# Second feed-forward of a gated two-layer block: distances in a first pass, products in a second, code matrices prepared during the attention before it

## The chip, the cores and the metric

The kernel runs on one core of one Trainium2 chip. The metric is the device time of one execution in microseconds (us), the median of several runs. Everything is float32 outside the first feed-forward.

## The reference, cut to what matters

32 sequences of 64 tokens with 512 features pass through attention, feed-forward, attention, feed-forward; each adds tanh(gate) times its output to x, and each reads a layer norm of x. Only the last step and the norm ahead of it are touched in substance:

```python
        x2 = x.reshape(-1, shape[-1])
        cw = _expand(centroids, codebooks)
        dots = x2 @ cw.T
        mu = jnp.mean(dots, axis=-1, keepdims=True)
        var = jnp.var(dots, axis=-1, keepdims=True)
        dots = (dots - mu) * jax.lax.rsqrt(var + 1e-05) * ln_weight
        soft = jax.nn.softmax(dots, axis=-1)
        m = soft > THRESH
        qmask = jnp.any(m, axis=-1)
        cmask = jnp.any(m, axis=0)
        kmask = jnp.repeat(cmask, CLS)
        W = _expand(codes, codebooks)
        y = x2 @ W.T + bias
        y = y * (qmask[:, None] & kmask[None, :]).astype(y.dtype)
...
    x = x + jnp.tanh(g_ffn[1]) * _L1_ffn_ref(_layernorm(x, axis=-1), L1_ffn_codebooks, L1_ffn_bias, L1_ffn_ln_weight, L1_ffn_codes, L1_ffn_centroids)
```

`x2` is 2048 x 512, `dots` 2048 x 32, `cw` and `W` are looked up in the codebooks by 32 x 32 and 32 x 512 codes, THRESH is 0.5 and CLS 16; `qmask` is one value a token, `cmask` one a cluster over all tokens. The mask by cluster needs the softmax of every token before the first output row can be finished. The products y do not need it.

## The kernel before

x stays in SBUF as 16 tiles of 128 tokens x 512. The kernel is a row of blocks (`nc.Block`), and all engines meet at the end of each block. Within a block each engine runs its own hand-written stream, and semaphores order them. `over_tiles` writes the first and last tiles out and loops over those between, two bodies a pass. "Turn t" below is the body with `it = t`; it may work on tiles t, t-1 and t-2 at once.

**Second attention** (`second_attention`, L1094 on). VectorE (DVE) copies transposed x to `xT` and the row maxima to `nmaxT` (L1364, L1367) at the head of a turn, computes maxima (L1418) at its end, adds the output to x (L1423), and takes the statistics `bn_stats` of the finished tile (L1426). TensorE (PE) waits for `nmaxT` before its score products (L1178, L1182). SyncE (SP) loads the context tile of the next turn (L1150, `ctx`, which PE transposes at L1217); after the last context tile it loads the tables of the second feed-forward (`next_weights.load`, L1451 to L1459): 2 MB of codes and some 0.5 MB of the rest, broadcast to partitions.

**Layer norm** (`layer_norms`, L1021), a block of its own: 16 `bn_aggr` (L1035), a square root on ScalarE (ACT, L1050), six small operations on 128x16 (L1039 to L1045), giving `rstd` and `nmr`.

**Second feed-forward** (`second_ffn`), one block:

1. Preparation. GpSimd (POOL) clears `books` and numbers the codes (L1518, L1520). DVE sorts the codebooks into `books` (L1601), splits them into a high part `bh` and a rest `bl` (L1606, L1610), marks the centroids' codes (`hotc`, L1608). PE forms the centroid matrix `pCW` (L1533), then W in 8 pieces of two products each from `hot[u]`, a 0/1 matrix that DVE makes from the codes (L1625, two buffers) while PE works (L1539, L1540). ACT and DVE copy W out of PSUM as `Wh` and `Wl` (L1577, L1614).
2. Loop over 16 tiles. DVE normalizes (L1619), PE transposes (L1548), ACT copies twice out of PSUM, `xT` and `xh` (L1584, L1585), DVE forms the rest `xl` (L1641). For the tile before, PE computes the distances to the centroids from `xT` (L1560) and the output from `xh` and `xl` in 12 products (L1563, L1564, L1567); DVE copies distances (L1645) and output plus bias into `y` (L1647).
3. Softmax and masks of all tiles at once, one chain of DVE operations on 128x512 (L1654 to L1679) with a square root and an exponential on ACT, and one product with ones on PE (L1571) that counts over tokens.
4. Masking. DVE masks four tiles and POOL twelve (L1687, L1526), DVE multiplies by the token's factor and adds to x (L1690), SP stores each tile (L1512).

Of the kernel before, what the change touches and what calls it, by code (L numbers as in the profile page):

```python
# [5 lines left out]
F32R = mybir.dt.float32r  # L6
# [1082 lines left out]
def second_attention(nc, io, sh, w_in, next_weights):  # L1089
# [8 lines left out]
    with ExitStack() as c:  # L1098
# [41 lines left out]
        out_done, added = sem("out_done"), sem("added")  # L1140
# [12 lines left out]

        @block.gpsimd
        def _(pool):
            pool.memset(VB[:, :, :, :, :, :, :].rearrange("p a b k o e n -> p (a b k o e n)"), 0.0).then_inc(zeroed, 1)
            pool.memset(KB[:, :, :, :, :, :].rearrange("p a b k e s -> p (a b k e s)"), 0.0).then_inc(zeroed, 1)
            pool.wait_ge(gbo_ready, 1)
# [180 lines left out]
        def _(dve):  # L1339
# [20 lines left out]
            def body(it, a, live, past):  # L1360
# [64 lines left out]
                if live(-2):  # L1425
                    dve.bn_stats(sh.stats[:, it - 2, :], sh.x[:, it - 2, :])  # L1426
# [9 lines left out]
VAR_STEPS = 5  # L1436


class SecondFfnWeights:


    def __init__(self, nc, c):
        sb = lambda n, s, dt=F32: c.enter_context(nc.sbuf_tensor("f1_" + n, s, dt))
        self.books = sb("books_in", [P, NU, SUB])
        self.codes, self.cents = sb("codes", [P, NU, D], I32), sb("cents", [P, NU, NCL], I32)
        self.bias, self.lnw = sb("bias", [P, D]), sb("lnw", [P, NCL])
        self.loaded = c.enter_context(nc.semaphore("f1_w_loaded"))
        self.loads = 16 * (1 + 2 * CG + 2)

    def load(self, sp, io):  # L1450
        sp.dma_start(self.books[:, :, :], io["L1_ffn_codebooks"].rearrange("(u c) k s -> (c k) u s", c=CG)).then_inc(self.loaded, 16)  # L1451
# [8 lines left out]


def second_ffn(nc, io, out, sh, w_in):

    with ExitStack() as c:  # L1467
# [3 lines left out]
        books_in, codes, cents, bias, lnw = w_in.books, w_in.codes, w_in.cents, w_in.bias, w_in.lnw  # L1471

        books = sb("books", [P, NU, P])
        code_id, code_idf = sb("code_id", [P, 1], I32), sb("code_idf", [P, 1])

        bh, bl = sb("bh", [P, NU, P], F32R), sb("bl", [P, NU, P], F32R)
        hot = sb("hot", [P, 2, D], F32R)
        hotc = sb("hotc", [P, NU, NCL])

        Wh, Wl, cT = sb("Wh", [P, KD, D], F32R), sb("Wl", [P, KD, D], F32R), sb("cT", [P, KD, NCL])  # L1480
        y = sb("y", [P, N, D])
        xn, xT = sb("xn", [P, 2, D]), sb("xT", [P, 2, KD, P])
        xh, xl = sb("xh", [P, 2, KD, P], F32R), sb("xl", [P, 2, KD, P], F32R)
        dots, cen, z = sb("dots", [P, N, NCL]), sb("cen", [P, N, NCL]), sb("z", [P, N, NCL])
        (mean, var, std, rs, rs2, top, total, kept, keep_t) = (sb(n, [P, N]) for n in ("mean", "var", "std", "rs", "rs2", "top", "total", "kept", "keep_t"))
        used, keep_c = sb("used", [P, NCL]), sb("keep_c", [P, NCL])
        pW = [pb(f"pW{k}", [P, D]) for k in range(2)]
        pCW = pb("pCW", [P, KD, NCL])
        pX = [pb(f"pX{k}", [P, KD, P]) for k in range(2)]
        pDot = [pb(f"pDot{k}", [P, NCL]) for k in range(2)]  # L1490
        zeroed, ids, ids_float, books_ready = sem("zeroed"), sem("ids"), sem("ids_float"), sem("books_ready")
        hot_ready, hotc_ready, expanded, w_high, w_copied, cents_expanded, cents_copied = (
            sem(n) for n in ("hot_ready", "hotc_ready", "expanded", "w_high", "w_copied", "cents_expanded", "cents_copied"))
        xn_ready, turned, x_high, x_low, dots_done, product, dots_used, product_used = (
            sem(n) for n in ("xn_ready", "turned", "x_high", "x_low", "dots_done", "product", "dots_used", "product_used"))
        step, std_ready, z_ready, exp_ready, used_ready, counted = (
            sem(n) for n in ("mask_step", "std_ready", "z_ready", "exp_ready", "used_ready", "counted"))
        cols_ready, masked, masked_pool, finished = (sem(n) for n in ("cols_ready", "masked", "masked_pool", "finished"))
        stored, books_split = sem("stored"), sem("books_split")
        block = c.enter_context(nc.Block())  # L1500
        ON_V = N // 4
        x_out = out.rearrange("(i b) s d -> (b s) i d", b=BPT)

        by_cluster = lambda t: y[:, bass.ds(t, 1), :].rearrange("p a (c n) -> p (a c) n", c=NCL)
        columns = lambda: keep_c[:, :].rearrange("p (c a) -> p c a", a=1).broadcast_to([P, NCL, CLS])

        @block.sync
        def _(sp):
            def body(it, b, live, past):
                if live(0):  # L1510
                    sp.wait_ge(finished, it + 1)
                    sp.dma_start(x_out[:, bass.ds(it, 1), :].rearrange("p a d -> p (a d)"), sh.x[:, it, :]).then_inc(stored, 16)  # L1512
            over_tiles(sp, body, 0, 0)
            sp.wait_ge(stored, 16 * N)

        @block.gpsimd
        def _(pool):
            pool.memset(books[:, :, :], 0.0).then_inc(zeroed, 1)  # L1518
            for q in range(CG):
                pool.iota(code_id[q * CODES:(q + 1) * CODES, :], pattern=[[0, 1]], base=0, channel_multiplier=1).then_inc(ids, 1)  # L1520
                pool.wait_ge(ids, q + 1)
            pool.wait_ge(cols_ready, 1)
            pool.wait_ge(product_used, N)
            with pool.Fori(ON_V, N, 1) as t:  # L1524
                yt = by_cluster(t)
                pool.tensor_tensor(yt, yt, columns(), ALU.mult).then_inc(masked_pool, 1)  # L1526

        @block.tensor
        def _(pe):
            pe.wait_ge(books_ready, 1)  # L1530
            pe.wait_ge(hotc_ready, 1)
            for u in range(NU):
                mm = pe.matmul(pCW[64 * (u % 2):64 * (u % 2) + 64, u // 2, :], books[:, u, 64 * (u % 2):64 * (u % 2) + 64], hotc[:, u, :], start=True, stop=True)  # L1533
            mm.then_inc(cents_expanded, 1)
            for u in range(NU):
                pe.wait_ge(hot_ready, u + 1)
                if u >= 4 and u % 2 == 0:
                    pe.wait_ge(w_copied, u // 2 - 1)
                pe.matmul(pW[u // 2 % 2][:, :], bh[:, u, :], hot[:, u % 2, :], start=(u % 2 == 0), stop=False)  # L1539
                pe.matmul(pW[u // 2 % 2][:, :], bl[:, u, :], hot[:, u % 2, :], start=False, stop=(u % 2 == 1)).then_inc(expanded, 1)  # L1540

            def body(it, b, live, past):
                if live(0):
                    pe.wait_ge(xn_ready, it + 1)
                    if past(0, 2):
                        pe.wait_ge(x_low, it - 1)
                    for k in range(KD):
                        mm = pe.transpose(pX[b][:, k, :], xn[:, b, k * P:(k + 1) * P], sh.ident[:, :])  # L1548
                    mm.then_inc(turned, 1)
                if live(-1):  # L1550
                    o = 1 - b
                    if not past(-1, 1):
                        pe.wait_ge(cents_copied, 1)
                        pe.wait_ge(w_copied, KD)
                    pe.wait_ge(x_high, it)
                    if past(-1, 2):
                        pe.wait_ge(dots_used, it - 2)
                        pe.wait_ge(product_used, it - 2)
                    for k in range(KD):
                        mm = pe.matmul(pDot[o][:, :], xT[:, o, k, :], cT[:, k, :], start=(k == 0), stop=(k == KD - 1))  # L1560
                    mm.then_inc(dots_done, 1)
                    for k in range(KD):
                        pe.matmul(pW[o][:, :], xh[:, o, k, :], Wh[:, k, :], start=(k == 0), stop=False)  # L1563
                        pe.matmul(pW[o][:, :], xh[:, o, k, :], Wl[:, k, :], start=False, stop=False)  # L1564
                    pe.wait_ge(x_low, it)
                    for k in range(KD):
                        mm = pe.matmul(pW[o][:, :], xl[:, o, k, :], Wh[:, k, :], start=False, stop=(k == KD - 1))  # L1567
                    mm.then_inc(product, 1)
            over_tiles(pe, body, 0, 1)
            pe.wait_ge(used_ready, 1)  # L1570
            pe.matmul(pCW[:, 0, :], sh.ones[:, :], used[:, :], start=True, stop=True).then_inc(counted, 1)  # L1571

        @block.scalar
        def _(act):
            for k in range(KD):
# [3 lines left out]
            def body(it, b, live, past):  # L1579
                if live(0):  # L1580
                    act.wait_ge(turned, it + 1)
                    if past(0, 2):
                        act.wait_ge(product, it - 1)
                    act.activation(xT[:, b, :, :], pX[b][:, :, :], ACT.Copy)  # L1584
                    act.activation(xh[:, b, :, :], pX[b][:, :, :], ACT.Copy).then_inc(x_high, 1)  # L1585
            over_tiles(act, body, 0, 0)
# [177 lines left out]
```

## Time and profile before

| | us |
|---|---|
| median of 3 runs (999.68 to 1002.88) | 1000.86 |
| the profiled execution, its own time | 1003.16 |
| its span in the profile | 1001.4 |
| busy in the span: PE / DVE / ACT / POOL | 831.4 / 725.2 / 596.1 / 171.6 |

The span runs from the first to the last instruction. A row of the timeline has start, duration, engine, line, operation, output<-input with its shape, and in brackets how long the engine sat idle before and what ended the wait. Durations of TensorE rows overlap, since matmuls are pipelined; the chain of waits gives the share of each that lies on the path. PEclk is the granted clock of TensorE as a share of 2.4 GHz.

### The profile page before, as it was taken

The page shows a single profiled execution, that of the slowest core. Times are in us where ns is not written, and L with a number is a line of the kernel's source. Part 1 is how long each engine was busy: PE and PEld are TensorE (multiplying, and loading weights), DVE is VectorE, ACT ScalarE, POOL GpSimd, SP SyncE. Part 2 cuts the span into 40 slices and gives each one's busy share as a digit, 9 for nine tenths or more (in the row PEclk, how much of TensorE's full clock was granted, in tenths as well). Part 3 has the DMA queues.
Part 4 walks back from the last instruction along what each step waited for, and adds up shares of the span by engine and source line. Part 5 has one row for each costly group of instructions (what it writes and reads, how often), then busy time and mean ns, then how long its engine had stood idle before and what let it go on. Part 6 is the DMA issues. An engine that isn't in the chain of part 4 may idle for free. (4 is left out here: it accounts for less than half of the span.)

```text
span 1001.4 us, 18177 instructions
## 1 busy us (share of the span) xinstructions
PE 831.4 (83%) x6485; PEld 615.7 (61%) x6500; DVE 725.2 (72%) x1338; ACT 596.1 (60%) x1143; POOL 171.6 (17%) x165
## 2 busy tenths in 40 slices
PE   1468999999999971999995899999999999559940
PEld 0256766766766750555552777787787887448830
DVE  6567777777777777799986577777777776464468
ACT  0975788788788764888884365465555556422210
POOL 5024243243243230000001110010010010000006
PEclk9879999999999985999998799999999999779975
DMA  8600000000000001400000000000000230000004
GB/s 307 222 11 12 22 12 12 21 10 10 21 10 11 2 1 46 84 1 0 0 1 10 22 11 23 11 10 21 11 10 10 49 75 1 1 1 0 0 1 168
DMA packets 20142, 31.42 MB, mean 31 GB/s; under 512 B 5185, under 2 KB 6337, under 8 KB 20097
## 3 DMA queue, kind: packets, MB, share of 16 engines
q1 hardware_dynamic: 19600, 30.76, 10.3%
q8 instruction: 27, 0.44, 0.2%
q14 instruction: 19, 0.15, 0.0%
q10 hardware_dynamic: 336, 0.07, 0.0%
q0 software_dynamic: 160, 0.00, 0.0%
HBM read 26.63 MB, written 4.19 MB: 31 GB/s over the span
## 5 line engine op out<-in xcount | busy, mean ns | idle before, releaser
L678 DVE TENSOR_REDUCE a_nmax<-a_pM 128x8 fp32r<-128x384 f32 x128 | 70.3, 549 | 72.2 <-PE a_pM L501 69.9
L480 POOL TENSOR_TENSOR a_VM<-a_vT,ones 32x544 f32<-32x544 f32 x64 | 87.2, 1362 | 179.0 <-DVE a_vT L717 175.4
L499 PE MATMUL a_pM<-a_KM,a_QD 128*128 128x192 f32 x512 | 114.5, 346 | 1.9 <-PEq L89 1.1
L524 PEld LDWEIGHTS a_pY<-a_ET,a_VM 128*64 128x64 f32 x2176 | 74.1, 141 | 47.7 <-issue 37.5
L499 PEld LDWEIGHTS a_pM<-a_KM,a_QD 128*128 128x128 f32 x512 | 82.5, 190 | 15.6 <-issue 9.0
L575 ACT ACTIVATE a_E<-a_pM 128x384 f32<-128x384 f32 x128 | 62.8, 491 | 43.7 <-PE a_pM L508 42.7
L524 PE MATMUL a_pY<-a_ET,a_VM 128*64 128x48 f32 (+2 forms) x2176 | 87.0, 228 | 0.6 <-ACT a_yraw L600 0.6
L1178 PE MATMUL a_pE<-a_QT,a_KB 128*128 128x256 f32 x256 | 82.2, 403 | 0.5 <-DVE a_nmaxT L1367 0.5
L686 DVE STREAM_TRANSPOSE a_ET<-a_E 128x1024 f32<-128x1024 f32 x64 | 78.2, 1224 | 0.0
L1371 DVE RECIPROCAL a_rec<-a_den 128x512 f32<-128x512 f32 x16 | 53.6, 3353 | 32.9 <-ACT a_den L1300 32.9
L1164 POOL TENSOR_TENSOR x<-x,a_gbo 128x512 f32 (+1 forms) x16 | 25.0, 1564 | 249.9 <-DVE a_xn L1343 247.4
L1182 PE MATMUL a_pE<-a_nmaxT,a_sel 128*128 128x128 f32 x256 | 66.9, 343 | 0.0
L1418 DVE TENSOR_REDUCE a_nmax<-a_pM 128x8 f32<-128x512 f32 x64 | 41.3, 687 | 33.1 <-PE a_pM L1198 32.8
L1245 PEld LDWEIGHTS a_pX<-a_xT,a_wq 128*128 128x128 f32 x512 | 58.4, 192 | 5.8 <-issue 5.8
L696 DVE RECIPROCAL a_rec<-a_den 128x128 f32<-128x128 f32 x64 | 58.7, 924 | 4.4 <-ACT a_den L589 4.4
L508 PE MATMUL a_pM<-a_nmax,a_identR 128*128 128x384 f32 x128 | 59.2, 462 | 2.9 <-DVE a_nmax L678 2.9
L1245 PE MATMUL a_pX<-a_xT,a_wq 128*128 128x128 f32 x512 | 61.3, 278 | 0.0
L1292 ACT ACTIVATE a_E<-a_pE 128x512 f32<-128x512 f32 x64 | 38.0, 594 | 25.9 <-PE a_pE L1182 24.2
L801 PE MATMUL f_pG<-gateT,f_xqT 128*128 128x344 bf16 x256 | 49.2, 315 | 4.8 <-DVE f_inter L886 3.4
L612 ACT ACTIVATE a_QD<-a_pP,a_bias 32x512 f32<-32x512 f32 x60 | 40.8, 680 | 20.3 <-PE a_pP L544 19.6
L1182 PEld LDWEIGHTS a_pE<-a_nmaxT,a_sel 128*128 128x128 f32 x256 | 48.6, 190 | 6.6
L1299 ACT ACTIVATE a_yraw<-a_pY 32x256 f32<-32x256 f32 x128 | 47.6, 372 | 2.7 <-PE a_pY L1192 1.6
(301 smaller groups left out, 1905.2 us busy)
## 6 DMA issues: line engine op xcount, KB each, us to landing
a_ctx<-in_ctx SPq DMA_DIRECT2D x32, 256.0 KB
x<-in_x SPq DMA_DIRECT2D x4, 1024.0 KB, 9.4
out<-x SPq DMA_DIRECT2D x16, 256.0 KB, 2.0
w_raw_down<-in_L_ffn_w_down SPq DMA_DIRECT2D x4, 688.0 KB, 14.1
w_raw_gate<-in_L_ffn_w_gate SPq DMA_DIRECT2D x1, 2560.0 KB, 18.9
w_raw_up<-in_L_ffn_w_up SPq DMA_DIRECT2D x1, 2560.0 KB, 17.4
f_codes<-in_L_ffn_codes SPq DMA_DIRECT2D x4, 512.0 KB, 8.5
a_wq_in<-in_L_xattn_Wq SPq DMA_DIRECT2D x1, 1024.0 KB, 5.7
```

Source lines behind the costliest of these rows:

```text
L480: pool.tensor_tensor(VM[rows, a, :, :, 0, n, :], vT[rows, :, :, :], ones, ALU.mult).then_inc(spread, 1)
L499: pe.matmul(p[:, i, :, :], QD[:, a, t, :, :].rearrange("p n t -> p (n t)"), KM[:, a, :, TB * t:TB * t + W0], start=(i == 0), stop=False, s ...
L508: pe.matmul(pM[m % NBM][:, :, :, :].rearrange("p i r c -> p (i r) c"), identR[:, :], row, start=False, stop=True, skip_group_check=True).t ...
L524: mm = pe.matmul(pY[a][r // 2][rows, lo:hi], VM[:, a, j, r, :, :, :].rearrange("p e n d -> p (e n d)"), ET[:, r, at:at + hi - lo], start=( ...
L575: act.activation(dst, pM[m % NBM][:, :, :, :], ACT.Exp, scale=HD0 ** -0.5).then_inc(exped, 1)
L678: dve.tensor_reduce(nmax[:, m, :], pM[m % NBM][:, :, :, :].rearrange("p i r c -> p (i r) c"), AX.X, ALU.max, negate=True).then_inc(maxed, 1)
L686: dve.transpose(ET[:, :, part], E[:, :, part]).then_inc(flipped, 1)
L696: dve.reciprocal(rec[:, part], den[:, part]).then_inc(inverted, 1)
L1178: pe.matmul(pE[kh][:, j, :], KB[:, a, b, kp, :, :].rearrange("p e s -> p (e s)"), QT[:, a, b, :, :].rearrange("p g s -> p (g s)"), start=T ...
L1182: mm = pe.matmul(pE[kh][:, j, gp * 2 * S:(gp + 1) * 2 * S], sel[:, b, gp, kp, :], nmaxT[:, :], start=False, stop=(gp == 1), skip_group_che ...
L1245: mm = pe.matmul(pX[:, g, :], wq[:, k, g, :], xT[:, k, :], start=(k == 0), stop=(k == KD - 1))
L1371: dve.reciprocal(rec[:, :, :, :], den[:, :, :, :]).then_inc(inverted, 1)
```

## The change

- **Order on SP.** `next_weights.load` is issued ahead of all context tiles of the second attention, not after them. The codes go into SBUF that the first feed-forward's weights held (`sh.f0w`).
- **Preparation moves.** POOL clears and numbers at the start of the second attention (`number`). On DVE, `sort` (8 copies, a cast, `bh`, `bl`, `hotc`) stands at the end of turn 2 of the second attention, and `mark_codes`, all 8 `hot` matrices into 8 buffers, at the end of turn 3, both in the part written out ahead of the loop.
- **Statistics.** 12 `bn_aggr` at the end of turn 14 and one in each of turns 15 to 17; the block `layer_norms` ahead of the second feed-forward goes away, its root and small operations now open the `second_ffn` block. A one-element square root stands ahead of it on ACT, a one-element exponential later.
- **Two passes.** PE first does transposes and distances of all 16 tiles, then the 12 products of each tile into a ring of 7 PSUM banks. `xh` and `xl` are kept for all tiles. No loops; every tile is written out.
- **Softmax** on DVE starts after the last distances, while PE runs the second pass. After tile 3 of that pass PE waits for `used` and does the count.
- **Masking.** One operation a tile applies token and column mask (`scalar_tensor_tensor`), one adds to x; both on DVE, in one stream with the copy of a later tile out of PSUM. POOL masks nothing.

In the last piece `take(t)` waits for `product` and copies the bank plus bias into `y`; `next_weights` is the object that holds the second feed-forward's tables.

```diff
@@ second_attention, SP @@
+            next_weights.load(sp, io)
             over_tiles(sp, body, 0, 0)
-            next_weights.load(sp, io)
@@ second_attention, DVE, end of body @@
-                    dve.bn_stats(sh.stats[:, it - 2, :], sh.x[:, it - 2, :])
+                    dve.wait_ge(added, it - 1)
+                    dve.bn_stats(sh.stats[:, it - 2, :], sh.x[:, it - 2, :]).then_inc(stat_ready, 1)
+                if isinstance(it, int) and it >= N - 2:
+                    dve.wait_ge(stat_ready, it - 2)
+                    for t in range(0 if it == N - 2 else it - 3, it - 2):
+                        dve.bn_aggr(sh.mv[:, t, :], sh.stats[:, t, :])
+                if not past(0, 2):
+                    pass
+                elif not past(0, 3):
+                    next_weights.sort(dve)
+                elif not past(0, 4):
+                    next_weights.mark_codes(dve, range(NU))
@@ second_ffn, PE @@
+            for t in range(N + 1):
+                if t < N:
+                    pe.wait_ge(xn_ready, t + 1)
+                    if t >= 2:
+                        pe.wait_ge(x_low, t - 1)
                     for k in range(KD):
+                        mm = pe.transpose(pX[t % 2][:, k * P:(k + 1) * P], xn[:, t % 2, k * P:(k + 1) * P], sh.ident[:, :])
                     mm.then_inc(turned, 1)
+                if t:
+                    u = t - 1
+                    pe.wait_ge(x_high, t)
+                    if u >= 2:
+                        pe.wait_ge(dots_used, u - 1)
                     for k in range(KD):
+                        mm = pe.matmul(pDot[u % 2][:, 0:NCL], xT[:, u % 2, k, :], cT[:, k, :], start=(k == 0), stop=(k == KD - 1))
+                    mm.then_inc(dots_done, 1)
+            pe.wait_ge(w_copied, KD)
+            pe.wait_ge(x_low, N)
+            for t in range(N):
+                if t == 5:
+                    pe.wait_ge(dots_used, N)
+                if t >= RING:
+                    pe.wait_ge(product_used, t - RING + 1)
+                for n, (a, w) in enumerate(((xh, Wh), (xh, Wl), (xl, Wh))):
+                    for k in range(KD):
+                        mm = pe.matmul(banks[t % RING][:, :], a[:, t, k, :], w[:, k, :], start=(n == 0 and k == 0), stop=(n == 2 and k == KD - 1))
+                mm.then_inc(product, 1)
+                if t == EARLY - 1:
+                    pe.wait_ge(used_ready, 1)
+                    pe.matmul(pCount, sh.ones[:, :], used[:, :], start=True, stop=True).then_inc(counted, 1)
@@ second_ffn, DVE, after the softmax @@
+            def mask(t):
+                dve.wait_ge(product_used, t + 1)
+                if t >= 2:
+                    dve.wait_ge(finished, t - 1)
+                dve.scalar_tensor_tensor(ym[:, t % 2, :].rearrange("p (c n) -> p c n", c=NCL),
+                                         y[:, t % RING, :].rearrange("p (c n) -> p c n", c=NCL), keep_t[:, t:t + 1], columns,
+                                         ALU.mult, ALU.mult).then_inc(masked, 1)
             def finish(t):
+                dve.wait_ge(masked, t + 1)
+                dve.tensor_tensor(sh.x[:, t, :], sh.x[:, t, :], ym[:, t % 2, :], ALU.add).then_inc(finished, 1)
+            for t in range(N + 1):
+                if t < N:
+                    mask(t)
+                if EARLY + t < N:
+                    take(EARLY + t)
+                if t:
+                    finish(t - 1)
```

How the instruction streams change, first on DVE in the second attention, at the end of turn 2 (a piece of the difference; the line numbers are those of the changed kernel, `f_` tensors belong to the second feed-forward):

```order
+L1428 BN_STATS stats<-x 128x6
+L1494 COPY f_books<-f_books_in 32x4x16 x8
+L1496 CAST f_code_idf<-f_code_id 128x1
+L1497 CAST f_bh<-f_books 128x1024
+L1498 TENSOR_TENSOR f_bl<-f_books,f_bh 128x1024
+L1499 TENSOR_SCALAR f_hotc<-f_cents,f_code_idf 128x256
+L1365 COPY a_xT<-a_pX 128x512
+L1368 CAST a_nmaxT<-a_pM 32x128
+L1372 RECIPROCAL a_rec<-a_den 128x512
```

Before, `a_xT` and `a_nmaxT` followed the statistics directly; now the sorting stands between, and one turn later the eight `f_hot` in the same place.

PE in the second feed-forward, before, one tile and the head of the next:

```order
L1548 MATMUL f_pX<-ident,f_xn 128x128 x4
L1560 MATMUL f_pDot<-f_cT,f_xT 128x32 x4
L1563 MATMUL f_pW<-f_Wh,f_xh 128x512
L1564 MATMUL f_pW<-f_Wl,f_xh 128x512
L1567 MATMUL f_pW<-f_Wh,f_xl 128x512 x4
```

and now, where the first pass ends and the second begins:

```order
L1562 MATMUL f_bank<-ident,f0w 128x128 x4
L1570 MATMUL f_bank<-f_cT,f0w 128x32 x8
L1581 MATMUL f_bank<-f_Wh,f_xh 128x512 x4
L1581 MATMUL f_bank<-f_Wl,f_xh 128x512 x4
L1581 MATMUL f_bank<-f_Wh,f_xl 128x512 x4
L1581 MATMUL f_bank<-f_Wh,f_xh 128x512 x4
```

The products stood behind each tile's distances; now they all stand behind the last distances.

DVE at the end of the kernel, from the last copy out of PSUM on:

```order
L1659 TENSOR_TENSOR f0w<-f_bank,f_bias 128x512
L1707 TENSOR_TENSOR x<-x,f0w 128x512
L1701 SCALAR_TENSOR_TENSOR f0w<-f0w,f_keep_t,f_keep_c 128x512
L1707 TENSOR_TENSOR x<-x,f0w 128x512
L1701 SCALAR_TENSOR_TENSOR f0w<-f0w,f_keep_t,f_keep_c 128x512
L1707 TENSOR_TENSOR x<-x,f0w 128x512
L1701 SCALAR_TENSOR_TENSOR f0w<-f0w,f_keep_t,f_keep_c 128x512
L1707 TENSOR_TENSOR x<-x,f0w 128x512
L1701 SCALAR_TENSOR_TENSOR f0w<-f0w,f_keep_t,f_keep_c 128x512
L1707 TENSOR_TENSOR x<-x,f0w 128x512 x2
```

Behind the last product there are eleven DVE operations; before, the softmax, four masks and sixteen additions stood there, and twelve masks on POOL.

## Rows read from the trace of the kernel before

**Rows 1.** Stretches: us, busy PE, PEld, DVE, ACT, POOL, PEclk, DMA, GB/s

```profile
640.00:820.00 180.00, 175.98 (x1141) 141.99 (x1141) 133.89 (x205) 101.18 (x255) 14.06 (x9) 1.00 0.13 28
897.00:962.00 65.00, 65.00 (x378) 55.72 (x376) 29.74 (x61) 16.30 (x30) 0.00 (x0) 1.00 0.00 1
...
975.40:998.30 22.90, 0.00 (x0) 0.00 (x0) 22.88 (x20) 0.00 (x0) 17.41 (x12) 0.50 0.39 146
```

**Rows 2.** Chain of waits: start, us on the path; one W product, one loop tile

```profile
888.60 0.43 PE f_pW L1539
...
900.99 0.44 PE f_pX L1548 x4
901.43 0.81 PE f_pDot L1560 x8
...
905.09 0.44 PE f_pX L1548 x4
```

**Rows 3.** Timeline, last statistics and the layer norm's block

```profile
878.16 0.69 DVE L1426 BATCH_NORM_STATS2 stats<-x 128x6 f32<-128x512 f32 x1
...
880.42 0.31 ACT L1050 ACTIVATE n_std<-n_mv,eps 128x16 f32<-128x16 f32 x1
...
881.89 0.18 DVE L1045 SCALAR_TENSOR_TENSOR nmr_all<-n_mv,rstd_all 128x16 f32<-128x16 f32 x1
```

**Rows 4.** Timeline, preparation of the second feed-forward

```profile
883.55 1.19 DVE L1601 COPY f_books<-f_books_in 32x64 f32<-32x64 f32 x8 [1.48 <-POOL f_books L1518]
...
885.70 1.22 DVE L1610 TENSOR_TENSOR f_bl<-f_books,f_bh 128x1024 fp32r<-128x1024 f32 x1
...
885.93 1.07 PE L1533 MATMUL f_pCW<-f_hotc,f_books 128*64 128x32 f32 x16 [8.60 <-DVE f_hotc L1608]
886.84 0.88 DVE L1625 TENSOR_SCALAR f_hot<-f_codes,f_code_idf 128x512 fp32r<-128x512 int32 x2
...
895.20 0.66 PE L1548 MATMUL f_pX<-ident,f_xn 128*128 128x128 f32 x4 [0.56 <-DVE f_xn L1619]
```

**Rows 5.** Groups by line, 896 to 962: count, busy us, mean ns, idle before

```profile
L1641 DVE TENSOR_TENSOR f_xl<-f_pX,f_xh 128x512 fp32r<-128x512 f32 x16 | 11.1, 692 | 5.5 <-ACT f_xh L1585 5.5
L1584 ACT ACTIVATE f_xT<-f_pX 128x512 f32<-128x512 f32 x16 | 9.6, 598 | 43.2 <-PE f_pX L1548 43.2
...
L1619 DVE TENSOR_SCALAR f_xn<-x,rstd_all,nmr_all 128x512 f32 x10 | 5.4, 541 | 0.1
```

**Rows 6.** Timeline, first softmax operation and the count

```profile
962.74 0.68 DVE L1654 TENSOR_REDUCE f_mean<-f_dots 128x16 f32<-128x512 f32 x1
...
974.45 0.64 PE L1571 MATMUL f_pCW<-f_used,ones 128*128 128x32 f32 x2 [12.35 <-DVE f_used L1678]
```

**Rows 7.** Masks and additions by line: ns min/median/max, first and last start

```profile
L1687 DVE TENSOR_TENSOR f_y<-f_y,f_keep_c x4: 691/1540/1543, 975.4 to 981.9; 128x512 f32 x3, 128x512 f32<-128x512 f32 x1
L1690 DVE SCALAR_TENSOR_TENSOR x<-f_y,f_keep_t,x x16: 737/1539/1542, 977.5 to 997.6; - x15, 128x512 f32<-128x512 f32 x1
```

**Rows 8.** Timeline of the second attention: context transposes, maxima, scores

```profile
564.85 1.06 PE L1217 MATMUL a_pC<-ident,a_ctx 128*128 128x128 f32 x4
...
604.64 0.27 DVE L1367 CAST a_nmaxT<-a_pM 32x128 fp32r<-32x128 f32 x1
...
605.82 0.60 PE L1178 MATMUL a_pE<-a_QT,a_KB 128*128 128x256 f32 x2
```

**Rows 9.** Stretches of the second attention's first turns, columns as in rows 1

```profile
559.30:562.70 3.40, 0.70 (x2) 0.30 (x2) 2.25 (x5) 2.94 (x5) 1.64 (x1) 0.95 0.00 0
562.70:569.10 6.40, 5.81 (x22) 4.84 (x23) 2.92 (x6) 1.88 (x2) 0.00 (x0) 0.50 0.14 41
```

**Rows 10.** SP timeline: first and last of the eleven table loads

```profile
794.75 0.41 SPq L1451 DMA_DIRECT2D f_books_in<-in_L_ffn_codebooks  x1
...
801.80 0.45 SPq L1459 DMA_DIRECT2D f_lnw<-in_L_ffn_ln_weight  x1
```

**Rows 11.** DMA busy tenths, 794 to 815 in 40 equal slices

```profile
DMA  0058995999995899999999999999997100001000
```

More of the change, by code:

```diff
@@ L1459, in load, with number, sort, mark_codes @@
         sp.dma_start(self.lnw[:, :], io["L1_ffn_ln_weight"].rearrange("(a n) -> a n", a=1).broadcast_to([P, NCL])).then_inc(self.loaded, 16)
+    def number(self, pool):
+        pool.memset(self.books[:, :, :], 0.0).then_inc(self.zeroed, 1)
+        for q in range(CG):
+            pool.iota(self.code_id[q * CODES:(q + 1) * CODES, :], pattern=[[0, 1]], base=0, channel_multiplier=1).then_inc(self.ids, 1)
+            pool.wait_ge(self.ids, q + 1)
+    def sort(self, dve):
+        st = Steps(dve, self.step, 0, 0)
+        dve.wait_ge(self.zeroed, 1)
+        dve.wait_ge(self.ids, CG)
+        dve.wait_ge(self.loaded, self.loads)
+        for q in range(CG):
+            rows = slice(q * CODES, (q + 1) * CODES)
+            for half in range(2):
+                at = half * CG * SUB + q * SUB
+                i = dve.tensor_copy(self.books[rows, half::2, at:at + SUB], self.books_in[rows, half::2, :])
+        st.mark(i)
+        st.done(dve.tensor_copy(self.code_idf[:, :], self.code_id[:, :]))
+        st.done(dve.tensor_copy(self.bh[:, :, :], self.books[:, :, :]))
+        st.mark(dve.tensor_tensor(self.bl[:, :, :], self.books[:, :, :], self.bh[:, :, :], ALU.subtract))
+        st.mark(dve.tensor_scalar(self.hotc[:, :, :], self.cents[:, :, :], self.code_idf[:, :], None, ALU.is_equal))
+    def mark_codes(self, dve, us):
+        for u in us:
+            dve.tensor_scalar(self.hot[:, u, :], self.codes[:, u, :], self.code_idf[:, :], None, ALU.is_equal)
 def second_ffn(nc, io, out, sh, w_in):
@@ L1486, in second_ffn @@
         used, keep_c = sb("used", [P, NCL]), sb("keep_c", [P, NCL])
[L1487 to L1493, printed above, removed]
@@ L1494, in second_ffn @@
-        xn_ready, turned, x_high, x_low, dots_done, product, dots_used, product_used = (
-            sem(n) for n in ("xn_ready", "turned", "x_high", "x_low", "dots_done", "product", "dots_used", "product_used"))
+        banks = [pb(f"bank{n}", [P, D]) for n in range(8)]
+        pW, pX, pDot = banks[0:2], banks[3:5], banks[5:7]
+        pCW, pCount = banks[2][:, 0:KD * NCL].rearrange("p (k n) -> p k n", k=KD), banks[7][:, 0:NCL]
+        expanded, w_high, w_copied, cents_expanded, cents_copied = (
+            sem(n) for n in ("expanded", "w_high", "w_copied", "cents_expanded", "cents_copied"))
@@ L1507, in _ @@
         @block.sync
         def _(sp):
[L1509 to L1513, printed above, removed]
-            sp.wait_ge(stored, 16 * N)
[L1516 to L1526, printed above, removed]
+            for t in range(N):
+                sp.wait_ge(finished, t + 1)
+                sp.dma_start(x_out[:, t, :], sh.x[:, t, :]).then_inc(stored, 16)
@@ L1565, in body @@
[L1565 to L1571, printed above, removed]
+            pe.wait_ge(w_copied, KD)
+            pe.wait_ge(x_low, N)
@@ L1573, in _, with high_part @@
         @block.scalar
         def _(act):
-            for k in range(KD):
+            act.activation(warm[:, :], sh.eps[:, :], ACT.Sqrt)
+            act.wait_ge(norm_step, 2)
+            act.activation(t2[:, :], sh.mv[:, :, 1], ACT.Sqrt, bias=sh.eps[:, :]).then_inc(norm_std, 1)
+            def high_part(k):
                 act.wait_ge(expanded, 2 * k + 2)
                 act.activation(Wh[:, k, :], pW[k % 2][:, :], ACT.Copy).then_inc(w_high, 1)
[L1579 to L1585, printed above, removed]
@@ L1651, in _, with take @@
+            take_dots(N - 1)
+            def take(t):
+                dve.wait_ge(product, t + 1)
+                dve.tensor_tensor(y[:, t % RING, :], banks[t % RING][:, :], bias[:, :], ALU.add).then_inc(product_used, 1)
             st = Steps(dve, step, 0, 0)
@@ L1672, in _ @@
             dve.tensor_tensor(cen[:, :, :], dots[:, :, :], over(top), ALU.subtract).then_inc(z_ready, 1)
+            take(0)
             dve.wait_ge(exp_ready, 1)
@@ L1676, in _ @@
             st.done(dve.tensor_tensor(dots[:, :, :], z[:, :, :], over(rs), ALU.is_gt))
+            dve.tensor_reduce(used[:, :], dots[:, :, :].rearrange("p n c -> p c n"), AX.X, ALU.max).then_inc(used_ready, 1)
             st.done(dve.tensor_reduce(kept[:, :], dots[:, :, :], AX.X, ALU.max))
-            dve.tensor_reduce(used[:, :], dots[:, :, :].rearrange("p n c -> p c n"), AX.X, ALU.max).then_inc(used_ready, 1)
             st.done(dve.tensor_scalar(keep_t[:, :], kept[:, :], sh.tanh_g[:, 3:4], None, ALU.mult))
+            for t in range(1, EARLY):
+                take(t)
```

197 lines of the change are left out of this document (85 added, 112 removed).

## The prediction

> **What bounds the kernel now.** I read the stretches first, since whole-kernel shares mix stages. In the second feed-forward's loop TensorE is busy for 65.0 of 65.0 us at the full clock, while VectorE works 29.7 and ScalarE 16.3 [rows 1]: this stage is bound by TensorE. The chain of waits gives its pace: from one tile's transposes at 900.99 to the next ones at 905.09 is 4.10 us, of which transposes take 0.44, distances 0.81 and the 12 products 2.85 [rows 2]. Then TensorE has nothing to do for 13 us but a count: the chain from the first softmax operation (962.74) to the count (974.45) is VectorE's [rows 6]. Masking and adding last from 975.4 to 998.3, with VectorE and GpSimd both at work [rows 1]. On the front side, the last statistics end at 878.85 and the first transposes start at 895.20 [rows 3, 4]; between them lie a block for the norm and the preparation of the tables. So of the last 122.5 us (878.9 to 1001.4) TensorE's loop is 67; the rest, 55, is serial. The change aims at these 55.
>
> **Front side, now 16.35 us.** The new block starts as the norm's block does. The root, which ran at 880.42, comes after a one-element root that I take for 0.25, so it ends at 881.0; the small operations took from there to 882.07 [rows 3], so now 882.35. Two normalizations (0.54 each [rows 5]) end at 883.4, `cT`, a quarter as wide (0.3), and the rests of W's first two quarters (0.69 each, as `xl` in [rows 5]) follow until 885.1. TensorE does not wait for the norm: from 879.2 it forms the centroid matrix (1.1 us [rows 4]) and the first 8 of 16 W products at 0.43 each, the pace of the half clock [rows 2], until 883.7. Products 9 to 12 wait for the first rest of W (884.4), 13 to 16 follow: 887.8. Then the transposes: **8.95 us instead of 16.35, gain 7.4**. At the full clock it would be 1.5 better, with later copies 2 worse.
>
> **First pass.** Per tile, ScalarE has two copies of 0.60, VectorE 0.69 + 0.54 + about 0.2, TensorE 0.44 + 0.81 [rows 2, 5]. None is far ahead, and they wait for each other in a ring over two tiles: distances 0.85, next transposes 0.5, two copies 1.1, handovers 0.15, so 2.6 for two tiles, 1.3 a tile. Bounds are 1.2 (ScalarE alone) and 1.6 (VectorE's full durations and its waits). From 887.8: first tile's transposes and copies until 889.6, ScalarE's two late copies of W until 890.8, second tile 891.9, fourteen more tiles 18.2, two late rests of W on VectorE 1.2, last distances and their copy 1.2: the last distances are in at 912.5.
>
> **Second pass.** 16 tiles of 2.8 are 45 us; bounds 44.2 (192 products at 0.23) and 45.6 (2.85 a tile [rows 2]). The softmax to the count (11.7 [rows 6], less 0.7, since `used` now comes before `kept`) runs beside four tiles, 11.2 us: TensorE waits 0.3 at most. VectorE then has mask, copy and addition, 2.1 us a tile under TensorE's 2.8, and catches up. GpSimd's masks go. The last product ends at 957.8.
>
> **Tail.** Eleven operations are left behind it. The first mask, before GpSimd started, took 691 ns; beside GpSimd the same operation took 1540, and additions 737 alone [rows 7]. GpSimd is silent now, so: one copy 0.69, six additions at 0.69, four masks (two operations in one, as the 737) 0.74, 7.8 in all. A mask that reads three inputs, one of them broadcast, is in no row; its bounds are 0.69 and twice that, 2.8 us more for four. The last addition started at 997.6 and took 0.7 [rows 7], the span ended 3.1 later; this store stays. End of span: 957.8 + 7.8 + 3.1 = 968.7, **gain 32.7** over the stage.
>
> **What the second attention pays.** This stage runs at TensorE's pace too (175.98 of 180 us busy, VectorE 133.89 [rows 1]), and VectorE's new work is put where VectorE is late. At the head of a turn `nmaxT` is done at 604.91 and the scores start at 605.82 [rows 8]: 0.9 us of room. Sorting took from 883.55 to 886.92 [rows 4] and has one more wait, 3.5; eight marks at the 0.41 that two in 0.88 give, 3.3. TensorE thus waits 2.6 and 2.4, **5.0**. Nothing gives it back, because TensorE is the bound; lower bound 0, if VectorE's delay were absorbed, upper 6.8. The twelve `bn_aggr` of turn 14 (0.9, 1.17 for sixteen) just fit in the room. A second price is the clock. After the idle stretch at 559.3 to 562.7, in which TensorE was busy 0.70, the clock was at half for the next 6.4 us [rows 9], which costs 3.2. The new gaps of 2.5 us are of that kind: between 0 and 6.4 for both, I take **2.0**.
> The table loads pass ahead of context tile 1. Issuing takes 7.5 us [rows 10], and the transfers, one context tile among them, were done by some 16 us after 794.7 [rows 11]. Started at 548, context tile 1 lands near 564; its transposes ran at 564.85 [rows 8]. If it overtook the tables, this would cost nothing; if it came last and the landing took its time, up to 2.5. I take **0.5**. The Trainium skill (DMA: Bandwidth & Descriptors, Queues, rings and completion order) says that each DMA engine takes descriptors in ring order, so by it the tile comes last; the term would be nearer 1.5 and the forecast 977. GpSimd's clearing and numbering fit before it is asked for anything.
>
> **Sum.** 32.7 - 5.0 - 2.0 - 0.5 = 25.2 less. Span 1001.4 - 25.2 = 976.2. The profiled execution's own time was 1003.2, so 978.0; the median of the runs is 2.3 below it, and the forecast is 1000.9 - 25.2 = **975.7**. About 0.3% (3 us) is what a measurement tells from no change.
>
> **Rivals.**
> 1. *The attention absorbs it.* If VectorE's 6.8 us disappear in turns 3 and 4 and the clock holds, the gain is 31 to 34: 967 to 970. For it: VectorE is idle a quarter of that stage [rows 1]. Against: its room at this very place is 0.9 [rows 8]. Chance 0.17.
> 2. *The attention pays the clock in full*, or the first pass starves TensorE into it. Both gaps cost 3.2 each, context tile 1 costs 2.5, and the first pass runs at 1.6: gain 25.2 - 4.4 - 2.0 - 4.2 = 14.6, time 986. For it: [rows 9]. Against: the first pass has TensorE at work 1.25 of 1.3 us. Chance 0.18. [...]
> 3. *The second pass runs at half clock* (the other side). If the first pass leaves the clock at half and it does not rise, each product costs 0.43 instead of 0.23, 192 of them 38 us more, time 1014: slower. It decides from some 126 slow products on, 25.2 by 0.20. Against: the same products, back to back, held the full clock for 65 us [rows 1], and after 6.4 us at half, mostly busy, the clock was up again [rows 9]. Chance 0.05.
> 4. *The overlap fails*: TensorE waits for `used` because the last distances come late on a crowded VectorE, or bank release stalls it. The softmax of 12 stays serial: gain 13, time 988. Against: four tiles equal its length, and seven banks reach past that. Chance 0.05.
>
> **Numbers.** Forecast 0.55, rivals 0.17, 0.18, 0.05, 0.05. The range takes the forecast's bounds and most of rivals 1 and 2: 966 to 987, nearly all of 0.85. Faster by over 0.3%: all but rival 3, less a little for its partial forms, 0.94; within 0.3% 0.01; slower 0.05.
>
> **What would show it.** In the second attention, gaps of 2.4 to 2.7 us before scores L1178 in turns 3 and 4, and whether PEclk falls behind them. First transposes 9 us after the last statistics. Distances of 16 tiles in 24 to 25 us, with PEclk at 1.00 from the second tile or so. Products in 45 us without a hole after tile 3. Masks at 0.74, and 7.8 us from the last product to the last addition. The prediction is wrong if the first pass takes over 30 us (then ScalarE or VectorE bounds it in a way that these rows hide), or if the attention loses more than 12.

## The result, and the profile after

The changed kernel takes 993.25 us, the median of 6 runs (990.93 to 994.82), against 1002.28 (999.68 to 1004.38, 6 runs) before, measured side by side: ratio 0.9917, 95% interval 0.9899 to 0.9934. It is faster by 9 us. The forecast was 975.7 with a range of 966 to 987, so the time lies outside the range by 6 us.

| | before | after |
|---|---|---|
| median | 1002.28 | 993.25 |
| the profiled execution, its own time | 1003.16 | 990.93 |
| its span | 1001.4 | 989.2 |
| busy: PE / DVE / ACT / POOL | 831.4 / 725.2 / 596.1 / 171.6 | 851.5 / 722.6 / 595.3 / 155.4 |

The profiled execution of after is the fastest of its six and that of before above its median, so between the profiles the gain is 12.2 us. TensorE is busy for 20 us more than before, though nothing in the change gives it more to do. That is the first hint.

The stretches of after's second feed-forward show where the time is (columns as in rows 1: start and end, length, busy PE, PEld, DVE, ACT, POOL, PEclk, DMA, GB/s):

```profile
895.60:902.20 6.60, 5.40 (x41) 4.50 (x39) 4.04 (x9) 5.10 (x10) 0.00 (x0) 1.00 0.00 0
902.20:933.40 31.20, 31.20 (x154) 31.08 (x154) 15.88 (x39) 13.10 (x25) 0.00 (x0) 0.50 0.01 1
933.40:936.80 3.40, 3.40 (x11) 2.71 (x11) 2.97 (x6) 0.00 (x0) 0.00 (x0) 0.55 0.00 0
936.80:978.80 42.00, 42.00 (x187) 34.55 (x185) 32.55 (x55) 2.43 (x4) 0.00 (x0) 1.00 0.16 60
978.80:989.20 10.40, 0.14 (x1) 0.00 (x0) 7.31 (x11) 0.00 (x0) 0.00 (x0) 0.76 0.43 162
```

The second row is what went wrong. In the first pass TensorE is busy for 31.20 of 31.20 us, without an idle moment, and its granted clock is half all the same. VectorE is busy for 15.9 and ScalarE for 13.1, so neither bounds it. The chain of waits gives the pace of a tile (start, us on the path):

```profile
904.93 0.91 PE f_bank L1562 x4
905.83 1.55 PE f_bank L1570 x8
907.38 0.91 PE f_bank L1562 x4
```

2.45 us a tile, against 0.44 + 0.81 for the same transposes and distances at the full clock [rows 2]. In the second pass the clock comes back within 3.4 us, under the products of 128x512, and stays.

The front side and the end, from the timeline of after:

```profile
887.65 0.69 DVE L1428 BATCH_NORM_STATS2 stats<-x 128x6 f32<-128x512 f32 x1
...
888.73 1.07 PE L1548 MATMUL f_bank<-f_hotc,f_books 128*64 128x32 f32 x16 [1.97 <-PEq L1098]
...
893.62 0.51 PE L1553 MATMUL f_bank<-f_hot,f_bh 128*128 128x512 f32 x1 [0.69 <-DVE f_Wl L1627]
...
895.58 1.04 PE L1562 MATMUL f_bank<-ident,f0w 128*128 128x128 f32 x8
...
978.97 0.69 DVE L1659 TENSOR_TENSOR f0w<-f_bank,f_bias 128x512 f32<-128x512 f32 x1 [0.58 <-PE f_bank L1581]
...
984.75 0.75 DVE L1701 SCALAR_TENSOR_TENSOR f0w<-f0w,f_keep_t,f_keep_c 128x512 f32<-128x512 f32 x1
985.41 1.28 DVE L1707 TENSOR_TENSOR x<-x,f0w 128x512 f32<-128x512 f32 x2
```

Between the last statistics (done at 888.34) and the first transposes lie 7.2 us, where 16.35 lay [rows 3, 4]; product 9 of W waits 0.69 for `Wl`, as the prediction had it. From the last product to the last addition it is 7.8 us, with masks at 0.75.

The second attention, at the heads of turns 1, 3 and 4, answers to [rows 8]:

```profile
565.27 1.12 PE L1218 MATMUL a_pC<-ident,a_ctx 128*128 128x128 f32 x4 [0.55 <-DMA a_ctx<-in_ctx]
...
609.77 0.70 PE L1179 MATMUL a_pE<-a_QT,a_KB 128*128 128x256 f32 x2 [2.52 <-DVE a_nmaxT L1368]
...
627.22 3.24 DVE L1503 TENSOR_SCALAR f_hot<-f0w,f_code_idf 128x512 fp32r<-128x512 int32 x8
...
631.39 0.69 PE L1179 MATMUL a_pE<-a_QT,a_KB 128*128 128x256 f32 x2 [2.24 <-DVE a_nmaxT L1368]
```

The two waits forecast as 2.6 and 2.4 are there with 2.52 and 2.24, and context tile 1 costs TensorE 0.55. For the stage as a whole, the row of the context transposes serves as a ruler in every kernel, since the first and the last stand in turns 0 and 15. Before and after (ns min, median, max; first and last start):

```profile
L1217 PE MATMUL a_pC<-ident,a_ctx x64: 272/273/421, 550.3 to 832.3; 128*128 128x128 f32 x64
```
```profile
L1218 PE MATMUL a_pC<-ident,a_ctx x64: 272/273/476, 549.9 to 840.4; 128*128 128x128 f32 x64
```

282.0 us before, 290.5 after: 8.5 more. Up to the last statistics it is 9.9 more (878.16 - 548.07 against 887.65 - 547.64, from the stage's start), for the clock was at half again in the last turns.

### The profile page after: what moved, and what is told of

Its sections match the earlier page's. It is cut to its first block and busy times, and to the rows that moved or that the text cites. A ratio compares the mean times of both kernels' runs of the same rounds, so it can differ in the third digit from the quotient of the medians.

```text
span 989.2 us, 17937 instructions
## 1 busy us (share of the span) xinstructions
PE 851.5 (86%) x6500; PEld 634.9 (64%) x6500; DVE 722.6 (73%) x1351; ACT 595.3 (60%) x1145; POOL 155.4 (16%) x153
## 5 line engine op out<-in xcount | busy, mean ns | idle before, releaser
L1179 PE MATMUL a_pE<-a_QT,a_KB 128*128 128x256 f32 x256 | 85.1, 415 | 5.3 <-DVE a_nmaxT L1368 5.3
L801 PE MATMUL f_pG<-f0w,f_xqT 128*128 128x344 bf16 x256 | 49.2, 316 | 4.5 <-DVE f_inter L886 3.1
```

Of the source, the lines that this page charges most:

```text
L1179: pe.matmul(pE[kh][:, j, :], KB[:, a, b, kp, :, :].rearrange("p e s -> p (e s)"), QT[:, a, b, :, :].rearrange("p g s -> p (g s)"), start=T ...
```

## The experiments

Two questions were open. Why is TensorE at half clock while it is busy all the time? And does the attention pay for VectorE's work as such, or for its place? In the experiments on the first, "unused product" is a 128x512 product of two matrices that are there anyway, into the one PSUM bank that is free until the count; its result is read by nothing. All experiments are edits of the changed kernel. In the texts "theory A" is, with its numbers, the one that puts the loss on what TensorE executes in the first pass.

### 1. One unused product of 128x512 a tile

```diff
                     mm.then_inc(dots_done, 1)
+                    pe.matmul(banks[7][:, :], bh[:, 0, :], hot[:, 0, :], start=True, stop=True)
```

> The changed kernel with one more 128x512 product a tile in the first pass, behind the distances, into an unused bank; its result is read by nobody. Theory A (the clock is lost to the kind of work: transposes and distances alone, however closely packed, do not hold the full clock, wide products among them do): PEclk near 1.00 all through the first pass, a tile takes 1.5 to 1.6 us instead of 2.45, the pass ends 11 to 13 us earlier, time near 981. Theory B (the clock fell because of gaps at the start of the pass and stays down for another reason): the clock stays at half, each tile costs 0.43 more, time near 1000.

982.62 us, ratio to before 0.9792 (0.9771 to 0.9812). Work was added, and the kernel is 10.6 us faster than the changed one. Four of the five runs lie at 981.0 to 982.9 with a mean clock of 0.943 to 0.948; the fifth, the one that was profiled, took 999.85, and the ratio leaves it out. Its trace tells why:

```profile
890.00:904.50 14.50, 12.07 (x75) 9.75 (x76) 8.66 (x24) 8.07 (x15) 0.00 (x0) 0.88 0.00 0
904.50:945.50 41.00, 41.00 (x174) 38.12 (x173) 18.71 (x45) 13.02 (x24) 0.00 (x0) 0.50 0.00 1
```

Here the clock fell early in the pass, as in the changed kernel, and the same one product a tile that held it in the other four did not bring it back in 41 us. So the same kernel's pass can run either way, and which way seems to be settled at its start. The four quick runs have no trace; that the clock was full in their first pass is read from their time and mean clock.

### 2. Distances twice

```diff
+                    for k in range(KD):
+                        pe.matmul(banks[7][:, 0:NCL], xT[:, u % 2, k, :], cT[:, k, :], start=(k == 0), stop=(k == KD - 1))
                     mm.then_inc(dots_done, 1)
```

> The changed kernel with the distances of each tile computed twice in the first pass (four more 128x32 products, the second result into an unused bank): more busy time of the same narrow kind, which also fills the early gaps. Theory A: the clock still falls and stays at half, 1.6 us more a tile, time near 1018. Theory B (gaps, too little busy time): TensorE has no gap, the clock stays full, a tile takes 2.1 us, time near 988.

1020.72 us, ratio 1.0164 (1.0129 to 1.0198), 27.5 more than the changed kernel. More work, and the same half clock, now for 64.8 us:

```profile
902.50:967.30 64.80, 64.80 (x304) 64.07 (x303) 23.07 (x58) 16.85 (x31) 0.00 (x0) 0.50 0.00 1
```

So more work as such doesn't bring the clock back: TensorE is busy throughout, at half. Adding products of 128x512 holds the full clock and adding products of 128x32 doesn't.

### 3. The sorting and the marks at another place

`sort` and 14 `bn_aggr` go behind `xl`'s counterpart `yl` in turn 16, `mark_codes` behind that of turn 17. There VectorE would wait for the output product next, and not TensorE for VectorE.

```diff
                     dve.tensor_tensor(yl[:, :, :, :], yT[:, :, :, :], yh[:, :, :, :], ALU.subtract).then_inc(y_low, 1)
+                if isinstance(it, int) and it >= N:
+                    dve.wait_ge(stat_ready, it - 2)
+                    for t in range(0 if it == N else it - 3, it - 2):
+                        dve.bn_aggr(sh.mv[:, t, :], sh.stats[:, t, :])
+                if isinstance(it, int) and it == N:
+                    next_weights.sort(dve)
+                if isinstance(it, int) and it == N + 1:
+                    next_weights.mark_codes(dve, range(NU))
```

> The changed kernel with sorting, marking and the gathered bn_aggr moved from turns 2, 3 and 14 of the second attention into turns 16 and 17, where VectorE waits 5.8 and 4.4 us for TensorE. Theory A (the 2.5 and 2.2 us waits of TensorE for nmaxT, with the half clock behind the second, are what the attention pays): both waits vanish, about 8 us less, time near 985; only the 0.5 us for context tile 1 stays. Rival (the attention is slowed by something else, such as the early loads): less than 3 us.

985.11 us, ratio 0.9831 (0.9809 to 0.9853): 8.1 less than the changed kernel. The timeline shows the marks inside a wait that VectorE has anyway; the addition to x behind them still waits 1.31 us for TensorE:

```profile
874.13 3.23 DVE L1501 TENSOR_SCALAR f_hot<-f0w,f_code_idf 128x512 fp32r<-128x512 int32 x8
...
878.67 0.75 DVE L1432 SCALAR_TENSOR_TENSOR x<-a_pC,tanh_g,x 128x512 f32<-128x512 f32 x1 [1.31 <-PE a_pC L1262]
```

The ruler of this kernel's attention is 283.5 us, 1.5 above before; the table loads were still ahead of the context tiles:

```profile
L1218 PE MATMUL a_pC<-ident,a_ctx x64: 272/273/473, 548.7 to 832.2; 128*128 128x128 f32 x64
```

### 4. Three output products a tile, from tile 4 on

If wide products hold the clock, the kernel's own should. Those of tiles 0 to 2 are spread over the first pass, three behind the distances of each tile from 4 on (W isn't complete earlier); the second pass does the rest, with the count after tile 6.

```diff
+MIX, MIX_FROM, MIX_TILES, COUNT_AFTER = 3, 4, 3, 6
...
                     mm.then_inc(dots_done, 1)
+                if MIX_FROM <= t < N:
+                    products(MIX, MIX_TILES)
```

> The changed kernel with the products of tiles 0 to 2 (36 of 192) spread over the first pass, three behind the distances of each tile from tile 4 on; the count follows tile 6 of the second pass. All work is real. Theory A: the clock holds, a tile of the first pass takes 1.95 to 2.1 us, the last distances come 5 us earlier and 8.3 us of products are already done, 13 to 15 us less, time near 979. Theory B: the clock stays at half, 3.7 us a tile, time near 1000.

1002.16 us, ratio 0.9993 (0.9974 to 1.0012): no gain left, and theory A's number missed by 23 us. The clock fell at about 905, in the distances of tile 1 (904.58 on). The first output products came at 911.02, at the half clock, and it stayed at half beside three of them a tile:

```profile
900.40:905.00 4.60, 3.68 (x24) 3.10 (x23) 1.58 (x3) 3.51 (x8) 0.00 (x0) 0.87 0.00 0
905.00:956.20 51.20, 51.20 (x207) 46.54 (x207) 18.44 (x45) 14.69 (x28) 0.00 (x0) 0.50 0.00 1
```

Either the interleaved form can't run at the full clock, or the profiled run of experiment 1 shows the rule: what holds the full clock doesn't bring it back. The next three tell these apart.

### 5. The same, with one unused product behind tiles 0 to 3

```diff
                     mm.then_inc(dots_done, 1)
+                    if u < 4:
+                        pe.matmul(banks[7][:, :], bh[:, 0, :], hot[:, 0, :], start=True, stop=True)
```

> Changed kernel; one unused 128x512 product behind the distances of tiles 0 to 3, and three real output products (of tiles 0 to 2) behind the distances of each tile from 4 on; the count after tile 6. Theory A (hysteresis: a few wide products hold the full clock, but don't bring it back once it has fallen): the clock is still full when tile 4 comes, so it stays full; TensorE is then bound by its own work, first pass about 4 x 1.6 + 12 x 1.95 = 30 us, second pass 36.5 us: 978 to 982. Theory B (three products among transposes and distances can't run at the full clock, whatever came before; interleaving itself is the fault): first pass 51 us at half as before, 1000 to 1003.

979.91 us (977.76 to 981.03), ratio 0.9773 (0.9753 to 0.9794). Four products of 128x512, the first of them at 902.21, ahead of where the clock used to fall, are worth 22 us against experiment 4, which differs in nothing else:

```profile
907.80:931.40 23.60, 23.60 (x174) 21.50 (x174) 13.65 (x35) 12.72 (x24) 0.00 (x0) 1.00 0.00 1
```

### 6. The unused product from tile 4 on, none before

```diff
+                    if u >= 4:
+                        pe.matmul(banks[7][:, :], bh[:, 0, :], hot[:, 0, :], start=True, stop=True)
```

> Changed kernel with one unused 128x512 product behind the distances of each tile from 4 on, none in tiles 0 to 3. Theory A (hysteresis): the clock falls in tiles 0 to 3 (at about 902 to 905) as in the changed kernel, and one wide product a tile, which held it in the earlier run, doesn't raise it: 12 x 0.43 more on a path at half clock, 997 to 1001, clock at half until the second pass. Theory B (one wide product a tile is enough at any time): the clock rises again in the first pass, 982 to 987.

999.19 us (10 runs, 995.02 to 1002.46), ratio 0.9961 (0.9943 to 0.9979), as the profiled run of experiment 1, and now no run is below 995. In the trace the clock fell at 903.6, and the first unused product came at 912.68:

```profile
903.60:945.20 41.60, 41.60 (x184) 39.64 (x185) 19.09 (x47) 15.10 (x28) 0.00 (x0) 0.50 0.00 1
```

### 7. Nothing until tile 8, there 24 unused products, then one a tile

```diff
+                    if u >= 8:
+                        for _ in range(24 if u == 8 else 1):
+                            pe.matmul(banks[7][:, :], bh[:, 0, :], hot[:, 0, :], start=True, stop=True)
```

> Changed kernel; nothing added for tiles 0 to 7, 24 unused 128x512 products behind the distances of tile 8, one behind those of each tile from 9 on. Theory A (what holds the clock doesn't bring it back, but a run of wide products does): the clock falls at about 902 to 905, rises within the 24 (as it rose 3.4 us into the second pass of the changed kernel), and then stays full through tiles 9 to 15 with one a tile: the 24 cost 8 to 10 us, the seven tiles save about 0.9 each, and the second pass starts at the full clock (saves 1.5): 993 to 997, which hardly differs from the changed kernel, so the granted clock decides. Theory B (one a tile held the clock in the earlier run only because it started before a fall of another kind, or by chance): it falls again in tiles 9 to 15, 1000 to 1005.

994.50 us (3 runs), ratio 0.9908 (0.9862 to 0.9954). The time was expected to tell little, and the clock shows both halves of the rule in one execution:

```profile
901.90:920.80 18.90, 18.90 (x93) 18.90 (x93) 11.25 (x27) 8.59 (x16) 0.00 (x0) 0.50 0.00 1
920.80:928.70 7.90, 7.90 (x25) 6.27 (x26) 1.02 (x3) 0.00 (x0) 0.00 (x0) 0.68 0.00 0
928.70:938.40 9.70, 9.66 (x80) 9.05 (x78) 5.83 (x15) 6.52 (x12) 0.00 (x0) 1.00 0.01 2
```

Half before the 24, rising among them, full behind them with one wide product a tile. From the transposes of one tile to the next the timeline has 1.56 us there (930.32 to 931.88), the unused product included; ahead of the 24 it had 2.46 (915.87 to 918.33):

```profile
915.87 1.09 PE L1562 MATMUL f_bank<-ident,f0w 128*128 128x128 f32 x4
916.76 1.75 PE L1570 MATMUL f_bank<-f_cT,f0w 128*128 128x32 f32 x8
918.33 1.09 PE L1562 MATMUL f_bank<-ident,f0w 128*128 128x128 f32 x4
...
930.32 0.60 PE L1562 MATMUL f_bank<-ident,f0w 128*128 128x128 f32 x4
930.75 0.98 PE L1570 MATMUL f_bank<-f_cT,f0w 128*128 128x32 f32 x8
931.57 0.48 PE L1574 MATMUL f_bank<-f_hot,f_bh 128*128 128x512 f32 x1
931.88 0.60 PE L1562 MATMUL f_bank<-ident,f0w 128*128 128x128 f32 x4
```

### 8. Both repairs together

The places of experiment 3, the mixture of experiment 4, and two unused products behind tiles 0 to 3.

> Changed kernel; sort and 14 bn_aggr behind y_low of turn 16 of the second attention and marks behind that of turn 17; two unused 128x512 products behind the distances of tiles 0 to 3, three real products a tile from 4 on, count after tile 6. If both causes add up (late: -8 us; clock kept: -11 to -14): 970 to 975. If the late placement only gained because the first pass was at half clock: 978 or more.

970.70 us, ratio 0.9680 (0.9658 to 0.9702): 9.2 below experiment 5, which had one unused product a tile and not two. The two gains add up, for the other places alone were worth 8.1. TensorE still sat idle for 1.0 us in a wait for context tile 1.

### 9. The table loads behind the context tiles again

```diff
-            next_weights.load(sp, io)
             over_tiles(sp, body, 0, 0)
+            next_weights.load(sp, io)
```

> The one before, with the table loads behind the context tiles again. If context tile 1's wait (0.55 us in the profile, and turn 1 starts 1.2 us later) is on the path: 0.5 to 1.3 us less than the one before, 969 to 974. If the attention makes it up: no difference. If the loads are late for turn 16: more.

967.17 us (964.49 to 968.38, 4 runs), ratio 0.9645 (0.9621 to 0.9668), the fastest kernel of this study: 35 us below the one before. With the sorting in turn 16 the tables are needed late, and nothing has to pass ahead of context tile 1. The ruler of the attention, in experiment 8 and here:

```profile
L1218 PE MATMUL a_pC<-ident,a_ctx x64: 272/273/476, 547.6 to 831.5; 128*128 128x128 f32 x64
```
```profile
L1218 PE MATMUL a_pC<-ident,a_ctx x64: 272/273/422, 550.8 to 832.8; 128*128 128x128 f32 x64
```

283.9 and 282.0, the latter what it was before the change. The time is 3.5 us less than experiment 8's, where 0.5 to 1.3 was expected. The ruler has 1.9 of it. The other 1.6 would fit a second thing: in experiment 8 the clock was at half once more in the last turns (852.7 to 856.1), and here it was not. Such a stretch of some 3.4 us stands there in all nine traces with the loads ahead of the context tiles, and in neither of the two with the loads behind (before, and this one), though TensorE has two waits of 1.2 and 0.5 us at that place in all eleven. Why, no run shows.

## Why the prediction was wrong in size and right in sign

The forecast was a span 25.2 us shorter; the profile's is 12.2 shorter. The missing 13.0 divide as follows, step by step:

- **First pass: the step that failed.** Forecast 24.7 us (887.8 to 912.5), measured 37.9 (895.58 to 933.43), +13.2, as much as the whole error. The prediction took each tile's transposes and distances at 1.25 us, their length in a stream where 12 products of 128x512 stood beside them [rows 2], and noted against its second rival that "the first pass has TensorE at work 1.25 of 1.3 us". It took being at work for what grants the clock. The change removes the wide products from this stream, and with 31.20 of 31.20 us at work the clock was half. Where it stays full, the forecast for this pass is right or a little high: in experiment 5 the pass lasts 33.0 us (899.27 to 932.25) with 40 products of 128x512 in it, 9.2 at 0.23 each, which leaves 23.8. The condition that the prediction named for its failure, over 30 us, came true, but with neither ScalarE nor VectorE as the bound.
- **Second attention.** Forecast 7.5, measured 9.9. The waits for `nmaxT` are 2.52 and 2.24 (forecast 5.0 in all: right), context tile 1 costs 0.55 as a wait (forecast 0.5). What was too small is the rest: the clock fell behind the second of the two waits (632.9 to 636.3) and again among the last turns (861.6 to 865.0), and the loads cost more than the wait they show. By experiments 3, 8 and 9 the ruler's 8.5 us divide into 1.5 to 1.9 for the loads ahead of the context tiles (283.5 and 283.9 against 282.0) and the rest, some 6.8, for VectorE's work in turns 2 and 3 with its clock. The half clock among the last turns, the other 1.4, is there whenever the loads are ahead (experiment 9), so it is the loads that it goes with. The last table load landed at about 564.7 (issued at 555.58, 9.1 us), and TensorE's wait for context tile 1, issued behind it, ended at 565.27. The Trainium skill's rule that descriptors are taken in ring order (DMA: Bandwidth & Descriptors, Queues, rings and completion order), by which the prediction priced this term at nearer 1.5, agrees with that order, and with the 1.5 to 1.9 better than the 0.5 that was taken.
- **Front side.** Forecast 8.95, measured 7.2: right in mechanism, 1.7 high. The clock was full from 892.3, which is the prediction's own "1.5 better", and nearly its size.
- **Second pass and overlap.** Forecast 45.3 from the last distances to the last product, measured 45.4, at the full clock but for the first 3.4 us; the count came without a wait. Rival 3 (the half clock stays, 1014) had the danger one pass too late: products of 128x512 restore the clock, as it argued, and it is the pass ahead of them that runs without it. Rival 4 (the overlap fails) didn't come.
- **Tail.** Forecast 7.8, measured 7.8. The mask with three inputs, one broadcast, is 0.75, at the lower of its two bounds. The final store ends 2.5 us after the last addition where 3.1 was taken, -0.6.
- The stage before began 0.4 earlier in this execution, which has nothing to do with the change.

13.2 + 2.4 - 1.7 + 0.1 - 0.6 - 0.4 = 13.0. Rival 2 came nearest in kind ("or the first pass starves TensorE into it", 986), for the wrong reason: TensorE was not starved in the 31.2 us at half. Rival 4's 988 is nearer as a number only. Of the two waits of the attention, 2.52 and 2.24, the clock fell behind the second and not the first; in the trace of experiment 4, with waits of 2.52 and 2.23 at the same places, it fell behind both (at 611 and at 635). The Trainium skill (TensorE: Matmul & The Clock Gate, Part 1 and HAM oscillation) lets the granted clock follow how busy TensorE has been and tells there of idle stretches as what halves it. For the first pass the trace disagrees, at 31.20 us busy of 31.20 and a clock of 0.50, and the measurement decides. The Trainium skill says on that page too, in Part 4 (PE-mode transpose), that the full clock doesn't engage for transposes, which don't count as busy in the same way. That would fit the 0.91 us of transposes in each tile, and it says nothing of the 1.55 us of distances.

What stays open is what about this stream fails to hold the clock.

- Transposes and products of 128x32 were never run apart.
- The products of 128x512 differ from the rest in more than width. Their operands (`bh` and `hot`, or `xh`, `xl`, `Wh` and `Wl`) are fp32r and each is one record, while the distances are fp32 and four of them are eight records, with weight loads busy for 31.08 of the 31.20 us. "Everything is float32" at the head of this text leaves that out. No run has a narrow product in fp32r or a wide one in fp32 in this pass, so "wide" here stands for all three.
- The fall itself comes in the first tiles, where TensorE still has idle moments (5.40 busy of the 6.60 us ahead of it). Experiment 5 has such moments too (7.31 of 8.50) and keeps the clock, so they don't suffice beside wide products. Whether a narrow stream without them would lose the full clock was not tried.
- What decided the odd run of experiment 1 is not known.

## What to carry to other kernels

Before wide matrix products are taken out of a stream to stand by themselves, ask at what clock the narrow ones that are left will run; a stream of transposes and 32-column products kept TensorE busy all the time at half clock, and one 128x512 product a tile, even an unused one, from the first tile on, paid for itself (0.3 us of work a tile, 0.9 us net gained) in four of five runs. Put it there before the clock falls: the same product after the fall bought nothing. Where that one product was followed by three of the kernel's own from tile 4 on (experiment 5), all four runs kept the gain. And work for an engine with spare time belongs where that engine waits for the bound one, not where the bound one waits for it; for the same sorting and marks that was 8 us.

## What was not expected of the hardware

- The granted clock was 0.50 for 31.2 us (after), 41.6 (experiment 6), 51.2 (experiment 4) and 64.8 (experiment 2) in stretches where the profile has TensorE busy throughout.
- It has memory. One product of 128x512 a tile held the full clock behind the 24 of experiment 7 and, by their times, in four of five runs of experiment 1; once the clock had fallen, one a tile (experiment 6) or three (experiment 4) left it at half until a run of nothing but such products came.
- An experiment with one run would have misled here: the profiled execution of experiment 1 took 999.85 us, its other four runs 981.0 to 982.9.
